# Second-step hops of a graph kernel: three bfloat16 parts against a float8 matrix, or two float32r parts against fetched float32r columns

## What was changed

`hop_parts` holds two float32r parts in float32 instead of three bfloat16 parts. The first sum `l1`, which widens `AT` anyway, also stores its float32r slots to a DRAM tensor `wide` (16 MB), by DMAs that ScalarE issues. `AT`'s place in SBUF is used again afterwards: in the second step it holds `W` and two buffers of columns, 1 MB each, fetched from `wide` for each hop, two hops ahead and before the store of the hop in front; in the last sum it holds the slots, which are fetched (the first quarter during the combining stage) instead of cast. A hop is then 2 products with the identity, 32 with the columns and one diagonal product; the diagonal product is now in the second hops too, where it adds the rows `base`, so the combining stage neither loads nor adds them. `HOPS_FIRST` stays 10, `HOPS_AFTER` changes, ScalarE copies the hops in front at other places among its search rounds, and GpSimd splits with two operations instead of four.

```diff
     HOPS_FIRST = 10
-    HOPS_AFTER = (3, 3, 1, 3, 3, 3, 3, 3)
+    HOPS_AFTER = (3, 3, 3, 3, 3, 3, 3, 1)
+    COLUMNS = 2
...
-    W = [room.take(f"n1_W{a}", [P, N], F32) for a in range(PAIR)]
+    spare = Room(nc, k.AT_at)
+    W = [spare.take(f"n1_W{a}", [P, N], F32) for a in range(PAIR)]
+    columns = [spare.take(f"n1_columns{u}", [P, NT, P], F32R) for u in range(COLUMNS)]
...
-    parts = room.take("n1_parts", [P, PARTS, D], BF16)
+    parts = room.take("n1_parts", [P, HALVES, D], F32R)
...
+            def load_columns(m):
+                if m >= COLUMNS:
+                    sp.wait_ge(out_summed, m - COLUMNS + 1)
+                i = m % NT
+                sp.dma_start(columns[m % COLUMNS][:].bitcast(F32),
+                             wide[i // QT, :, :, i % QT * P:(i % QT + 1) * P]).then_inc(columns_in[m % COLUMNS], 16)
+
+            def fetch_for(m):
+                if m + COLUMNS < 2 * NT:
+                    load_columns(m + COLUMNS)
+                if m + 2 < 2 * NT:
+                    load_addend(m + 2)
...
+            def run_hops(a, b):
+                for m in range(a, b):
+                    fetch_for(m)
+                    if m > a:
+                        store_hop(m - 1)
+                if b > a:
+                    store_hop(b - 1)
...
-                for n in range(PARTS):
-                    nc.tensor.matmul(out, k.identb[:], k.X3[:, node, n, :], start=n == 0, stop=False)
+                for n in range(HALVES):
+                    nc.tensor.matmul(out, k.identr[:], k.X2[:, node, n, :], start=n == 0, stop=False)
+                pe.wait_ge(columns_in[m % COLUMNS], 16 * (m // COLUMNS + 1))
                 for j in range(NT):
-                    for n in range(PARTS):
-                        last = nc.tensor.matmul(out, k.AT[:, j, node * P:(node + 1) * P], k.X3[:, j, n, :], start=False,
-                                                stop=m >= NT and j == NT - 1 and n == PARTS - 1)
-                if m < NT:
-                    pe.wait_ge(addend_in[m % 2], 16 * (m // 2 + 1))
-                    pe.wait_ge(diagonal_ready, m + 1)
-                    last = nc.tensor.matmul(out, diagonal[:], addend[m % 2][:], start=False, stop=True)
-                last.then_inc(out_summed, 1)
+                    for n in range(HALVES):
+                        nc.tensor.matmul(out, columns[m % COLUMNS][:, j, :], k.X2[:, j, n, :], start=False,
+                                                stop=False)
+                pe.wait_ge(addend_in[m % 2], 16 * (m // 2 + 1))
+                pe.wait_ge(diagonal_ready, m + 1)
+                nc.tensor.matmul(out, diagonal[:], addend[m % 2][:], start=False, stop=True).then_inc(out_summed, 1)
...
-            for r in range(ROUNDS):
-                round_of(1, r)
-                copy_hop(r)
-            for m in range(ROUNDS, HOPS_FIRST):
+            round_of(1, 0)
+            copy_hop(0)
+            round_of(1, 1, None, lambda: copy_hop(1))
+            copy_hop(2)
+            round_of(1, 2)
+            copy_hop(3)
+            round_of(1, 3, None, lambda: copy_hop(4))
+            copy_hop(5)
+            round_of(1, 4)
+            for m in range(6, HOPS_FIRST):
                 copy_hop(m)
...
                 ch.link(nc.gpsimd.tensor_copy(parts[:, 0, :], rows))
-                ch.link(nc.gpsimd.tensor_tensor(rows, rows, parts[:, 0, :], ALU.subtract))
-                ch.link(nc.gpsimd.tensor_copy(parts[:, 1, :], rows))
-                nc.gpsimd.tensor_tensor(parts[:, 2, :], rows, parts[:, 1, :], ALU.subtract).then_inc(parts_ready, 1)
+                nc.gpsimd.tensor_tensor(parts[:, 1, :], rows, parts[:, 0, :].bitcast(F32),
+                                        ALU.subtract).then_inc(parts_ready, 1)
...
# sum_and_normalise, ScalarE (fetched: the last sum; otherwise the first)
+                if fetched:
+                    if q:
+                        act.dma_start(slots[:, j, :].bitcast(F32), wide[q, :, j, :]).then_inc(slot_in[j], 16)
+                    return
+                if q:
+                    act.wait_ge(slot_stored[j], 16 * q)
                 nc.scalar.copy(slots[:, j, :], k.AT[:, j, q * QW:(q + 1) * QW]).then_inc(slot_ready, 1)
+                if s:
+                    store_slot(s - 1)
+
+            def store_slot(s):
+                act.wait_ge(slot_ready, s + 1)
+                act.dma_start(wide[s // NT, :, s % NT, :], slots[:, s % NT, :].bitcast(F32)).then_inc(slot_stored[s % NT], 16)
...
# combine_and_support
-                for rows, buf in ((base, b_rows), (hops, h_rows), (raised, x_rows), (attended, a_rows)):
+                for rows, buf in ((hops, h_rows), (raised, x_rows), (attended, a_rows)):
...
+                sp.dma_start(k.fetched[:, t, :].bitcast(F32), wide[0, :, t, :]).then_inc(slots_in, 16)
...
-                nc.gpsimd.tensor_tensor(y[u][:], b_rows[u][:], h_rows[u][:], ALU.add).then_inc(added, 1)
...
-                nc.vector.tensor_tensor(y[t % RING][:], y[t % RING][:], a_rows[t % RING][:], ALU.add).then_inc(whole, 1)
+                nc.vector.tensor_tensor(y[u][:], h_rows[u][:], a_rows[u][:], ALU.add).then_inc(whole, 1)
```

More of the change, by code:

```diff
@@ L107, in __init__ @@
         room = Room(nc, (nc.sbuf_base + 31) // 32 * 32)
+        self.AT_at = room.at
         self.AT = room.take("AT", [P, NT, N], F8)
-        self.ident = room.take("ident", [P, P], F32)
-        self.identb = room.take("identb", [P, P], BF16)
+        self.identr = room.take("ident", [P, P], F32R)
+        self.ident = self.identr[:].bitcast(F32)
         self.eps = room.take("eps", [P, 1], F32)
@@ L123, in __init__ @@
         self.parts_at = room.at
-        self.X3 = room.take("X3", [P, NT, PARTS, D], BF16)
+        self.X2 = room.take("X2", [P, NT, HALVES, D], F32R)
         self.upper = room.at
@@ L154, in project_tile @@
         last = nc.tensor.matmul(out, xT[:, f, :], w[:, f, :], start=first and f == 0, stop=final and f == FT - 1)
-    return last
[L158 to L163, removed]
     return last
@@ L193, in prepare_and_score @@
     raw = [room.take(f"raw{u}", [P, N], F32) for u in range(RING)]
+    ident = room.take("ident_made_here", [P, P], F32)
     ones = room.take("ones", [P, 1], BF16)
@@ L268, in _ @@
         def _(pool):
-            nc.gpsimd.memset(k.ident[:], 0.0).then_inc(ident_made, 1)
+            nc.gpsimd.memset(ident[:], 0.0).then_inc(ident_made, 1)
             pool.wait_ge(ident_made, 1)
-            nc.gpsimd.affine_select(out=k.ident[:], in_=k.ident[:], compare_op=ALU.not_equal, fill=1.0, base=0,
+            nc.gpsimd.affine_select(out=ident[:], in_=ident[:], compare_op=ALU.not_equal, fill=1.0, base=0,
                                     pattern=[[-1, P]], channel_multiplier=1).then_inc(ident_made, 1)
             pool.wait_ge(ident_made, 2)
-            nc.gpsimd.tensor_copy(k.identb[:], k.ident[:])
+            nc.gpsimd.tensor_copy(k.identr[:], ident[:]).then_inc(ident_made, 1)
             nc.gpsimd.memset(gat.seq[:, :, :, DH:DC], 1.0)
@@ L306, in count_rows @@
                 return last
-            pe.wait_ge(ident_made, 2)
+            pe.wait_ge(ident_made, 3)
             turn(0)
@@ L847, in slot_free, with hop_sums @@
             eng.wait_ge(summed, (q + 1) * QT)
-def hop_sums(nc, pe, outs, slots, parts, slot_ready, slot_used, split, summed, kept):
+def hop_sums(nc, pe, outs, slots, parts, slot_there, slot_used, split, summed, kept):
     for q in range(NQ):
@@ L859, in hop_sums @@
         for j in range(NT):
-            pe.wait_ge(slot_ready, q * NT + j + 1)
+            slot_there(q, j)
             if q == 0:
@@ L866, in hop_sums @@
         last.then_inc(summed, QT)
-    pe.wait_ge(slot_ready, NQ * NT)
+    for j in range(NT):
+        slot_there(NQ - 1, j)
     for n in range(QT):
@@ L921, in _, with slot_there @@
         def _(pe):
-            hop_sums(nc, pe, ps, slots, X2, slot_ready, slot_used, split, summed, kept)
+            def slot_there(q, j):
+                pe.wait_ge(slot_ready, q * NT + j + 1)
+            hop_sums(nc, pe, ps, slots, X2, slot_there, slot_used, split, summed, kept)
         @block.scalar
@@ L962, in _, with sum_and_normalise @@
                 dve.wait_ge(kept, t + 1)
-def sum_and_normalise(nc, k, name, base, bias_row, out, keep):
+def sum_and_normalise(nc, k, name, base, bias_row, out, keep, wide):
     RING = 4
@@ L969, in sum_and_normalise @@
     X2 = room.take(f"{name}_X2", [P, NT, HALVES, D], F32R)
-    slots = room.take(f"{name}_slots", [P, NT, QW], F32R)
+    fetched = not keep
+    slots = k.fetched if fetched else room.take(f"{name}_slots", [P, NT, QW], F32R)
     rows = [room.take(f"{name}_rows{u}", [P, D], F32) for u in range(RING)]
@@ L980, in sum_and_normalise @@
     slot_ready = nc.alloc_semaphore(f"{name}_slot_ready")
+    slot_stored = [nc.alloc_semaphore(f"{name}_slot_stored{j}") for j in range(0 if fetched else NT)]
+    slot_in = [nc.alloc_semaphore(f"{name}_slot_in{j}") for j in range(NT if fetched else 0)]
```

(87 more changed lines are left out.)

## What the kernel has to compute

```python
def _L2_gnn_ref(X, S, W1, W2, W3, U1_0, U1_1, U2_0, U2_1, gamma, beta):
    S = S + jnp.eye(n)
    R = S / jnp.clip(S.sum(axis=1, keepdims=True), 1e-12)
    Xf, Xa = (X, X)
    for s in range(2):
        A = _adj_from_feats(Xa, W1, W2, W3)   # softmax, top 90% of the mass kept, softmax
        Xf = R @ Xf                           # one hop
        Xa = A @ Xa
        Z = Z + (Xf @ U1s[s] + Xa @ U2s[s])
    Y = X + Z
    return layernorm(Y) * gamma + beta

def _L3_gnn_ref(x, adj, weight, bias):
    return jnp.matmul(adj, jnp.matmul(x, weight)) + bias

x = layernorm(x + _L0_gnn_ref(...)); x = layernorm(x + _L1_gnn_ref(x, adj, adj))
x = layernorm(x + _L2_gnn_ref(...)); x = layernorm(x + _L3_gnn_ref(x, adj, ...))
```

## The kernel as it stood

| what | us |
|---|---|
| median of three runs (lowest to highest) | 2649.23 (2648.21 to 2651.38) |
| the profiled execution: its own time | 2651.47 |
| its span | 2649.7 |
| second step: first product to last hop's end | 1660.3 to 2413.5 |
| combining stage: from there to the first product of the last sum | 2413.5 to 2524.9 |
| last sum: first product to the end | 2524.9 to 2649.7 |
| busy over the span: TensorE, VectorE, ScalarE, GpSimd | 2360.8, 1691.8, 1235.7, 343.3 |

### One profiled run, no edit

The page is one execution under the profiler, slowest core; times in us unless marked ns, Lnnn a source line. Parts: engine busy times, 40 slices in busy tenths (PEclk is TensorE's granted clock), DMA queues, the critical chain, the costliest instruction groups (busy, mean ns, idle before and its releaser), DMA issues. The chain is left out here.

```text
span 2649.7 us, 31718 instructions
## 1 busy us (share of the span) xinstructions
PE 2360.8 (89%) x12496; PEld 1521.4 (57%) x12496; DVE 1691.8 (64%) x2379; ACT 1235.7 (47%) x1669; POOL 343.3 (13%) x249
## 2 busy tenths in 40 slices
PE   9789899999669997997999799899996999995898
PEld 4568799999337785544555355444443444442377
DVE  6830499997573334446665112799999999833845
ACT  5520699996241231212322111746898988410342
POOL 0000033333027100000000000152330000001100
PEclk9889999999889998998999899999997999997999
DMA  8140112220146113320000121111103000004512
GB/s 318 50 197 1 66 74 86 86 87 29 56 126 201 34 53 127 98 79 13 16 21 19 64 67 52 43 50 36 36 26 111 22 14 17 20 20 163 186 44 88
DMA packets 83550, 191.89 MB, mean 72 GB/s; under 512 B 11184, under 2 KB 15280, under 8 KB 79280
## 3 DMA queue, kind: packets, MB, share of 16 engines
q1 hardware_dynamic: 81088, 185.60, 20.2%
q10 hardware_dynamic: 2304, 4.20, 0.4%
HBM read 126.58 MB, written 63.18 MB: 72 GB/s over the span
## 5 line engine op out<-in xcount | busy, mean ns | idle before, releaser
L624 PE MATMUL hd_ps<-hd_V,hd_B 128*128 128x198 bf16 x4096 | 355.8, 249 | 14.1 <-DVE hd_B L568 8.5
L624 PEld LDWEIGHTS hd_ps<-hd_V,hd_B 128*128 128x128 fp8e4 x4096 | 353.8, 98 | 16.1 <-DMA hd_V<-values 5.9
L655 ACT ACTIVATE hd_B<-s1b,steep_s 128x2048 fp8e4<-128x2048 f32 x174 | 331.0, 1989 | 13.6 <-PE hd_ps L624 13.6
L1714 PE MATMUL n_banks<-X,AT 128*128 128x512 bf16 x1536 | 336.8, 379 | 0.0
L1735 PE MATMUL n_banks<-X,n_WT 128*128 128x512 f32 x512 | 255.2, 651 | 32.4 <-ACT n_WT L1832 32.4
L1714 PEld LDWEIGHTS n_banks<-X,AT 128*128 128x128 fp8e4 x1536 | 150.4, 98 | 181.6 <-issue 0.7
L1429 PE MATMUL n_banks<-X,n_WT 128*128 128x512 f32 x512 | 230.7, 599 | 7.0 <-ACT n_WT L1468 7.0
L583 DVE TENSOR_SCALAR hd_B<-s1b,minus_s 128x2048 fp8e4<-128x2048 f32 x82 | 149.1, 1881 | 137.6 <-PEq L2308 137.6
L493 PE MATMUL lo_ps<-lo_V,AT 128*128 128x264 bf16 x1536 | 182.9, 282 | 25.1 <-ACT C L485 12.9
L1735 PEld LDWEIGHTS n_banks<-X,n_WT 128*128 128x128 f32 x512 | 103.0, 209 | 151.5 <-issue 130.9
L825 PE MATMUL l_ps<-l_X,l_slots 128*128 128x512 f32 x768 | 178.9, 396 | 6.6 <-DVE l_X L818 6.6
(11 more groups left out here) (268 smaller groups left out, 3557.1 us busy)
## 6 DMA issues: line engine op xcount, KB each, us to landing
raw<-in_adjT SPq DMA_DIRECT2D x16, 1024.0 KB, 6.2
s1b<-s_rows SPq DMA_DIRECT2D x16, 1024.0 KB, 6.5
ns_raw<-in_adj SPq DMA_DIRECT2D x64, 256.0 KB, 3.0
values<-lo_V SPq DMA_DIRECT2D x16, 792.0 KB, 11.5
hd_V<-values SPq DMA_DIRECT2D x16, 792.0 KB, 4.5
l_rows<-x SPq DMA_DIRECT2D x32, 256.0 KB, 2.7
hop_parts<-n_parts SPq DMA_DIRECT2D x16, 384.0 KB, 2.6
X<-hop_parts SPq DMA_DIRECT2D x1, 6144.0 KB, 19.1
```

What stands on the lines that cost most here:

```text
L624: return nc.tensor.matmul(ps[q][:, i % QT // 2, (i % 2) * PARTS * BOTH:(i % 2 + 1) * PARTS * BOTH], B[h % 2][:, j, i * P:(i + 1) * P], V[h ...
L655: last = nc.scalar.activation(B[h % 2][:, j, :], s1b[h % 2][:], ACT.Sigmoid, bias=gat.steep_s2[:, j, h:h + 1], scale=STEEP, saturate=False)
L1714: last = nc.tensor.matmul(out, k.AT[:, j, node * P:(node + 1) * P], k.X3[:, j, n, :], start=False, stop=m >= NT and j == NT - 1 and n == P ...
```

## On the chip

Run time went down by 1.4%.

The changed kernel takes 2612.24 us (median; 2610.17 to 2616.41; four runs) against 2648.72 us; the ratio is 0.9862, with a 95% interval of 0.9848 to 0.9877: faster by 36.5 us (2648.72 - 2612.24), or 1.4%. The forecast was 2621 us, with a range of 2605 to 2634.

What follows compares the result with a forecast made beforehand. The prediction took VectorE to bound the second step, nearly level with TensorE. Its terms, tail -24.4, loop -5, combining stage -2, last sum +2.2 and stores +1, gave -28 us: 2621 us, range 2605 to 2634 us.

Steps and rivals of the forecast that it cites:

- the tail: Hops behind the second step's last pair: one of 8.8 us instead of three filling 33.2 us, 24.4 us less; the main term.
- VectorE sets the pace: Second step's pairs: VectorE bounds them, so cheaper hops inside mostly become TensorE idle time; only what follows the last pair counts fully.
- The price of a hop: Second application's new hop: 34 float32r products of 0.232 us, 7.9 us, plus a diagonal product of about 0.9 us: 8.8 us.
- The loop: Second step's pairs: 5 us gained, from part of VectorE's idle time and GpSimd's two operations per hop instead of four.
- The combining stage: Loses its GpSimd add and one load ahead of its first tile: 2 us gained.
- The last sum: Last quarter waits some 3 us for a 256 KB fetch instead of 0.80 us for a cast: 2.2 us lost.
- The stores in the earlier sum: The 64 stores added in the earlier sum may cost 1 us.
- The way to a slower kernel: Column fetches of 18 us make ten front hops need some 160 us, not 121; VectorE starves; about 2662 us; slower 0.05.

## Looking back

### Why the forecast of a faster kernel was right, and which of its terms were too small

**The main cause: two hops left the tail, where each counts in full.** The forecast said that VectorE sets the pace of the pairs, so that only what stands behind the last pair counts whole, and put 24.4 us on one hop of 8.8 us in the place of three of 11. Measured from the last pair's norm to the end of the last hop: 68.3 us before, 43.7 us after, 24.6 us less (23.8 us of it in the hops, 0.8 us in the last pair's own products). Most of that is the place of the hops and not their price. With nothing but the two hops moved, still in bfloat16, the kernel took 2627.4 instead of 2647.5 us: 20 of the 36.5 us, with one line. With everything of the change but the move it took 2630.4 us. A bfloat16 hop costs 11 us and a float32r hop 8.8 us, so the price of the one hop that remains in the tail is worth 2.2 us. What the two hops would cost at their new place the forecast did not price. The trace of the kernel before shows why it was little: TensorE stood idle for 19.4 us behind the third pair, and with the two bfloat16 hops there the pairs together took 3.5 us longer.

**VectorE sets the pace: right.** The last four pairs took 304.4 us before and 306.0 us after, although their hops became cheaper by 2.2 us each; what TensorE saved became its own waiting (8.5 us instead of 3.5 us before the last pair, and up to 3.8 us for ScalarE's diagonal in a hop).

**The price of a hop: right.** 34 float32r products of 0.232 us and a float32 product of a diagonal gave 8.8 us, and hops follow each other in the trace at 8.8 us.

**The loop: the causes named were right in part, the term too small.** Forecast: 5 us; measured: 11.5 us (the three pairs behind the first norm took 13.2 us less, the last four 1.6 us more). It was named as a sum of waits and of GpSimd's fewer operations, without a size for either. The trace before had the size: the same 102 VectorE instructions took 78 us in a pair with GpSimd's splits and 72.7 us without. For the second and third pair behind the first norm the number of GpSimd's operations is shown to be the cause: they took 82.8 and 81.1 us before and 79.1 and 79.8 us after, and with the two operations put back into each split 83.0 and 81.2 us. The first pair fell from 84.1 to 75.8 us and stayed there with the operations put back, so its gain is one of order and not of number, and the forecast named no change of order (the operations put back cost VectorE 8.7 us of busy time ahead of the first norm instead). In the changed kernel all ten splits in front stand ahead of that pair's norm, where three stood behind it: GpSimd is busy 5 us in the pair instead of 22 us, and VectorE's busy time is 5.2 us less. Another 2.8 us were VectorE's wait for logits behind ten hops that ended late (TensorE turned the first pair's weights at 1798.9 us, where the norm had come at 1793.0 us); in the changed kernel the ten hops end at 1768.7 us, and that wait is gone. No run separates the new order from the earlier end.

The Trainium skill's page "SBUF — State Buffer" (section "SBUF: two separate sides") says that VectorE, in an operation with two inputs in SBUF, and a GpSimd operation that reads SBUF contend for a pair of ports, which is an exclusive lock held for a whole instruction. The trace before agrees in kind: a test of `E`, which reads it twice, began at 1801.25 us just behind a GpSimd subtraction at 1801.21 us and took 3.26 us instead of 2.35 us, and a subtraction that began inside a test at 1797.56 us took 2.88 us instead of 1.16 us.

**The front gained nothing.** From the second step's first product to the first norm both kernels took 132.7 us. VectorE was busy 2.7 us less there, but its first test of `E` came 2.1 us later after the first product (22.5 instead of 20.4 us). At that place TensorE waited 3.5 us for query columns, behind the first 1 MB of columns, but before it had waited 3.1 us for ScalarE. What differed more is the granted clock: the next eight products took 0.63 us each at a clock of 0.50, where before they took 0.39 us at 1.00. This is not shown to come from the change, for the time to the first test was 21.9 us with only two hops moved in the kernel before, and 21.7 to 22.7 us over the executions with the new hops. No kernel with another order of these loads was run.

**The combining stage: too small.** Forecast: 2 us, for a missing add and a missing load ahead of the first tile; measured: 8.0 us. The forecast took the add for a delay of the first tile alone. VectorE's busy time in the stage fell by 4.7 us (78.2 to 73.4 us). With a GpSimd add put back that VectorE does not wait for, the stage grew by 2.6 us and VectorE's busy time by 2.7 us, so a part of the gain came from every tile. Of the rest, the trace shows VectorE's first add 1.5 us earlier after the last hop (11.9 instead of 13.5 us) and 2.7 us of waits for GpSimd's adds at the second and third tiles that became 1.0 us of waits for a load; these parts were read from the traces and not isolated, and neither were the other 2 us of busy time.

**The last sum: right in sign, too small.** Forecast: 2.2 us lost; measured: 5.4 us. The wait ahead of the last quarter rose from 0.80 to 2.84 us, as forecast. What was left out is what came behind the wait: the 128 products of that quarter took 31.64 us instead of 29.29 us. The windows view shows the granted clock: of the kernel before, around and behind its wait of 0.80 us; and of the changed kernel, before its wait, in the six us behind it, and after:

```profile
2613.80:2617.00 3.20, 2.45 (x11) 2.05 (x12) 2.23 (x5) 0.80 (x2) 0.00 (x0) 1.00 0.22 82
2617.00:2620.00 3.00, 3.00 (x15) 2.49 (x14) 2.50 (x6) 0.30 (x1) 0.00 (x0) 1.00 0.42 117
...
2513.00:2567.90 54.90, 54.90 (x236) 43.90 (x234) 20.78 (x42) 2.06 (x7) 0.00 (x0) 1.00 0.68 207
...
2571.00:2574.00 3.00, 3.00 (x10) 2.36 (x10) 2.50 (x6) 0.30 (x1) 0.00 (x0) 0.70 0.25 86
2574.00:2577.00 3.00, 3.00 (x11) 2.36 (x10) 2.50 (x6) 0.29 (x1) 0.00 (x0) 0.74 0.45 138
2577.00:2603.00 26.00, 25.45 (x110) 20.14 (x108) 15.46 (x32) 1.48 (x5) 0.00 (x0) 1.00 0.28 97
```

At 0.80 us of idle time, before, the clock stayed at 1.00. In three more kernels with the changed last sum, waits of 2.8 to 3.0 us were followed by 31.6 to 32.9 us for the same products. About 1 us more stood in the products of the first three quarters (89.86 instead of 88.90 us), which went from 87.3 to 91.4 us over the executions of all kernels, so it says nothing.

**The stores in the earlier sum cost nothing:** its products took 88.9 and 29.3 us, and its last quarter waited 0.80 us as before; the forecast had 1 us.

**The way to a slower kernel, a fetch of 18 us for a hop's columns, did not come:** 1 MB in pieces of 512 bytes landed in 6.0 us (at most 7.7 us), and 1 MB in pieces of 8 KB, a load of the adjacency matrix in the same kernel, in 5.8 us. The Trainium skill's page "DMA: Bandwidth & Descriptors" (section "Specifications") gives 512 bytes as the least size for line rate, and the two numbers agree with that.

Together, the terms that missed were loop -6.5, combining stage -6.0, last sum +3.2 and stores -1 us beyond the forecast; the tail alone was within 0.2 us. So the forecast had the main term, while its smaller terms of gain and of loss were mostly too small, and their misses partly offset each other.

### What to carry to other kernels

Where one engine paces a loop, look first at how much of another engine's filler work stands behind the loop's last turn: moving two hops forward into idle time was worth 20 us with one line, while hops that were cheaper by a fifth changed nothing in the last four pairs (304.4 and 306.0 us). Size the effect of an assisting GpSimd from the trace, by the busy time of the same VectorE instructions in a turn with its work and in one without. A stage that waits for a late load can pay twice, for the wait and for slower TensorE products behind it: here 2.0 us more of waiting came with 2.35 us more for the 128 products behind.

### What the runs showed of the hardware that was not expected

- Two more GpSimd operations of 128x512 in each of 16 splits made the kernel 29 us slower. In the trace VectorE's busy time up to the fourth pair grew by 11.7 us, and 11.2 us more (12.20 - 0.99) went to its wait for a short cross-partition maximum that stands behind ten splits in GpSimd's order.
- GpSimd stood idle for 5.9 to 6.3 us between a split and that maximum in every kernel traced, waiting for nothing that the profile shows.
- GpSimd's subtraction of 128x512 itself took from 1.15 to 3.25 us within one kernel (the one before), beside the same VectorE work.
- An idle time of 2.84 us of TensorE was followed by about 6 us at a mean granted clock of 0.70 to 0.74, between its levels of 1.2 and 2.4 GHz, and the 128 products behind it took 2.35 us longer than behind an idle time of 0.80 us, where the clock stayed at 1.00.
